# Last node layer in split f32r halves, and a join in four parts

## What was changed

- The last layer's f32 matmuls become three f32r products each of split halves (high x high, low x high, high x low). VectorE masks off the low bits, ScalarE copies the result as the high half, GpSimd subtracts it for the low half.
- In `tensor_program` the last expert's first layer and both `expert2` come ahead of the first spread matmul; both expert pairs' part of the last layer comes at the end of the iteration.
- The edges are joined in four parts of 52 steps (80 loads each).
- The zeroing takes eight indirect writes a part (four of 64 rows, four of 128), during that part's own steps; its source is a buffer of its own, shared with the halves of y and `w5_t`.
- Nine row buffers instead of twelve; five buckets counted in a step instead of three.

```diff
-    SETS_OF_PART = (2, 3, 3)
+    SETS_OF_PART = (2, 2, 2, 2)
+    N_ZERO_WRITES = NSMALL + ENDS // 2
-        NATTR, NPAY, NROWS, NDEST, NTB, NSLOT, NXA, NIB = 3, 3, 12, 4, 4, 3, 3, 4
+        NATTR, NPAY, NROWS, NDEST, NTB, NSLOT, NXA, NIB = 3, 3, 9, 4, 4, 3, 3, 4
-                bucket_at.setdefault(at + b // 3, []).append((k, b))
-            at += -(-NB // 3) + 1
+                bucket_at.setdefault(at + b // 5, []).append((k, b))
+            at += -(-NB // 5) + 1
-            first = 2 if k == 0 else max(q for q in sizes_at if sizes_at[q][0] == k) + 1
-            last = min([q for q in sizes_at if sizes_at[q][0] == k + 1] + [parts[0][1] + 2])
-            for r in range(NZ):
-                ends_at.setdefault(first + r * (last - first) // NZ, []).append((k, r))
+            first, last = parts[k][0] + 4, parts[k][1] - 2
+            for r in range(N_ZERO_WRITES):
+                ends_at.setdefault(first + r * (last - first) // N_ZERO_WRITES, []).append((k, r))
-        U = {name: i for i, name in enumerate(("h1_0", "h1_1", "e1_0", "e1_1", "h2", "e1_2", "e2_0", "e1_3", "e2_1"))}
+        U = {name: i for i, name in enumerate(("h1_0", "h1_1", "e1_0", "e1_1", "h2", "e1_2", "e1_3", "e2_0", "e2_1"))}
...
+            def final_halves(g, halves, weights, first, done):
+                terms = ((0, 0), (1, 0), (0, 1))
+                for t in range(nt[g]):
+                    for i, (a, b) in enumerate(terms):
+                        mm = e.matmul(half(BO, t), halves[a][:, t * P:(t + 1) * P], weights[b], start=first and t % 2 == 0 and i == 0, stop=done and i == len(terms) - 1, skip_group_check=True)
+                return mm
...
+                    layer1(h, "e1_3", lambda a, k: we1[a][:, 3, k, :])
                     expert2(h, 0)
+                    expert2(h, 1)
                     e.wait_ge(s_w5_t, h + 1)
                     e.matmul(bank[BG][:, 0:w], spread_r[:, 0, :], w5_t[:, 0:w], start=True, stop=True).then_inc(s_spread, 1)
-                    layer1(h, "e1_3", lambda a, k: we1[a][:, 3, k, :])
-                    e.wait_ge(s_hid, hid_no(h, "h2"))
+                    e.wait_ge(s_h2_high, h + 1)
+                    e.wait_ge(s_h2_low, h + 1)
...
-                    final(h, h2, w3, True, False)
+                    final_halves(h, h2_halves, w3_halves, True, False)
                     final(h, w5_t, b3_r[:], False, False)
-                    e.wait_ge(s_mul, 2 * h + 1)
-                    final(h, e2[:, 0, :], we3[:, 0, :], False, False)
                 if light:
                     e.wait_ge(s_xn, g + 1)
...
                 if heavy:
-                    expert2(h, 1)
+                    e.wait_ge(s_mul, 2 * h + 1)
                     e.matmul(bank[BG][:, 0:w], spread_r[:, 1, :], w5_t[:, 0:w], start=True, stop=True).then_inc(s_spread, 1)
...
                 if heavy:
-                    e.wait_ge(s_mul, 2 * h + 2)
-                    final(h, e2[:, 1, :], we3[:, 1, :], False, True).then_inc(s_out_ps, 1)
+                    for q in range(2):
+                        e.wait_ge(s_e2_high, 2 * h + q + 1)
+                        e.wait_ge(s_e2_low, 2 * h + q + 1)
+                        mm = final_halves(h, [a[:, q, :] for a in e2_halves], [a[:, q, :] for a in we3_halves], False, q == 1)
+                    mm.then_inc(s_out_ps, 1)
...
+            def weighted(g, q):
...
+                e.tensor_tensor(e2[:, q, 0:w], e2r[:, q, 0:w], bank[BG][:, 0:w], ALU.mult).then_inc(s_mul, 1)
+                e.wait_ge(s_mul, 2 * g + q + 1)
+                e.tensor_scalar(e2_top[:, q, 0:w].bitcast(i32), e2[:, q, 0:w].bitcast(i32), HIGH_BITS, None, ALU.bitwise_and).then_inc(s_e2_top, 1)
...
+                e.activation(h2_halves[0][:, 0:n * P], h2_top[:, 0:n * P], ACT.Copy).then_inc(s_h2_high, 1)
...
+                e.tensor_tensor(h2_halves[1][:, 0:w], h2[:, 0:w], h2_top[:, 0:w], ALU.subtract).then_inc(s_h2_low, 1)
...
+                e.tensor_tensor(e2_halves[1][:, q, 0:w], e2[:, q, 0:w], e2_top[:, q, 0:w], ALU.subtract).then_inc(s_e2_low, 1)
```

More of the change, by code:

```diff
@@ L69, in gnn_ffn @@
     NZ = NSMALL + ENDS
+    N_ZERO_WRITES = NSMALL + ENDS // 2
     ZERO_ROWS = 64
-    assert NB + CL - 1 <= ZERO_ROWS
+    assert NB + CL - 1 <= ZERO_ROWS and ENDS % 2 == 0 and 2 * ZERO_ROWS == P
     ONES_AT = 3 * ED
@@ L91, in sem @@
             return ctx.enter_context(nc.semaphore(name))
-        NATTR, NPAY, NROWS, NDEST, NTB, NSLOT, NXA, NIB = 3, 3, 12, 4, 4, 3, 3, 4
-        s_w, s_src, s_src_g, s_src_rest, s_zero_ends = sem("s_w"), sem("s_src"), sem("s_src_g"), sem("s_src_rest"), sem("s_zero_ends")
+        NATTR, NPAY, NROWS, NDEST, NTB, NSLOT, NXA, NIB = 3, 3, 9, 4, 4, 3, 3, 4
+        s_w, s_src, s_src_g, s_src_rest, s_zero_ends, s_ends_up = sem("s_w"), sem("s_src"), sem("s_src_g"), sem("s_src_rest"), sem("s_zero_ends"), sem("s_ends_up")
         s_attr = [sem(f"s_attr{i}") for i in range(NATTR)]
@@ L127, in gnn_ffn @@
         s_out_ps, s_o = sem("s_out_ps"), sem("s_o")
+        s_late_top, s_late_high, s_late_low = sem("s_late_top"), sem("s_late_high"), sem("s_late_low")
+        s_h2_top, s_h2_high, s_h2_low = sem("s_h2_top"), sem("s_h2_high"), sem("s_h2_low")
+        s_e2_top, s_e2_high, s_e2_low = sem("s_e2_top"), sem("s_e2_high"), sem("s_e2_low")
         w_all = sb("w_all", list(weights.shape), f32)
@@ L150, in gnn_ffn @@
         we1 = [w[:, K * SH1:].rearrange("p (e k m) -> p e k m", e=E_, k=K) for w in w1_halves]
-        yt_halves = [sb(f"yt_{half}", [P, K, TN * P], f32r) for half in ("high", "low")]
+        held = sb("held", [P, Z * ROW // 2], f32r)
+        yt_halves = [held[:, i * K * TN * P:(i + 1) * K * TN * P].rearrange("p (k t) -> p k t", k=K) for i in range(2)]
         HIGH_BITS = -(1 << 12)
@@ L159, in gnn_ffn @@
         spread_r = sb("spread_r", [P, E_ // 2, P], f32r)
-        w5_t = sb("w5_t", [P, TN * P], f32r)[:]
         iota_row = sb("iota_row", [P, P], f32)
@@ L175, in gnn_ffn @@
         SUMS = (NB + 1) * BW
-        sums_all = sb("sums", [P, max(SUMS, Z * ROW // 2)], f32)
-        sums = sums_all[:, 0:SUMS]
+        sums = sb("sums", [P, SUMS], f32)
         offs = sb("offs", [1, sum(n_ch)], i32)
@@ L181, in gnn_ffn @@
         last_load = sb("last_load", [1, 1], f32)
-        ARENA = 33980
+        ARENA = 27200
         arena = sb("arena", [P, ARENA], f32)
@@ L211, in gnn_ffn @@
         blocks_to = carve([NGM], f32)
-        zeros_row = carve([NGM], f32)
+        zeros_row = carve([max(NGM, G)], f32)
         place = cnt_i.bitcast(f32)
@@ L231, in gnn_ffn @@
         SM = max(SETS_OF_SORT)
+        w3_top_at = top[0]
         sort_u = [carve([G * SM], u16, GP) for _ in range(2)]
@@ L239, in gnn_ffn @@
         iota_16 = carve([BLOCK * P], f16)
-        slot_hot = [carve([TS, BLOCK * P], f16) for _ in range(NSLOT)]
+        SLOTS = NSLOT * TS * BLOCK * P // 2
+        with nc.sbuf_tensor("slots", [P, SLOTS], f32) as slots:
+            slot_hot = [slots[:, i * SLOTS // NSLOT:(i + 1) * SLOTS // NSLOT].bitcast(f16).rearrange("p (t c) -> p t c", c=BLOCK * P) for i in range(NSLOT)]
+        late = sb("late", [P, 2 * (OUT + E_ // 2 * OUT) + 6 * TN * P], f32r)
+        w3_halves = [late[:, i * OUT:(i + 1) * OUT] for i in range(2)]
+        we3_halves = [late[:, (2 + 2 * i) * OUT:(4 + 2 * i) * OUT].rearrange("p (q m) -> p q m", q=2) for i in range(2)]
+        h2_halves = [late[:, 6 * OUT + i * TN * P:6 * OUT + (i + 1) * TN * P] for i in range(2)]
+        e2_halves = [late[:, 6 * OUT + (2 + 2 * i) * TN * P:6 * OUT + (4 + 2 * i) * TN * P].rearrange("p (q t) -> p q t", q=2) for i in range(2)]
+        w3_top = arena[:, w3_top_at:w3_top_at + OUT]
+        we3_top = arena[:, w3_top_at + OUT:w3_top_at + 3 * OUT].rearrange("p (q m) -> p q m", q=2)
+        assert w3_top_at + 3 * OUT <= top[0]
         begun = [carve([GS, P], f16) for _ in range(NSLOT)]
@@ L300, in gnn_ffn @@
         e2 = carve([2, TN * P], f32)
+        e2_top = carve([2, TN * P], f32)
+        h2_top = carve([TN * P], f32)
         lg = carve([TN, E_], f32)
@@ L316, in gnn_ffn @@
         w5 = carve([TN, 3, 3, E_ + 1], f32)
+        w5_t = held[:, 2 * K * TN * P:(2 * K + 1) * TN * P]
         o = [carve([TN, D], f32) for _ in range(2)]
@@ L338, in in_pairs @@
             return a.rearrange("p t (c u) -> p t c u", u=2)
-        zsrc = sums_all[:].bitcast(bf16)
+        zsrc = held[:].bitcast(bf16)
         idx_f = iota_chunk[0:GP, 0:G]
@@ L407, in gnn_ffn @@
         for k in range(NPARTS):
-            first = 2 if k == 0 else max(q for q in sizes_at if sizes_at[q][0] == k) + 1
-            last = min([q for q in sizes_at if sizes_at[q][0] == k + 1] + [parts[0][1] + 2])
-            for r in range(NZ):
-                ends_at.setdefault(first + r * (last - first) // NZ, []).append((k, r))
+            first, last = parts[k][0] + 4, parts[k][1] - 2
+            for r in range(N_ZERO_WRITES):
+                ends_at.setdefault(first + r * (last - first) // N_ZERO_WRITES, []).append((k, r))
```

(94 more changed lines are left out.)

3 lines of the change are left out of this document (added).

## The computation

```python
x1 = layernorm(x)                                            # (12500, 256)
t = relu(edge_attr @ W_time.T + b_time)                      # (212500, 64)
mean = segment_sum(t, src) / maximum(counts, 1)              # per node
fused = relu(concat(relu(x1 @ W_down.T + b_down), mean) @ W_fusion.T + b_fusion)
x = x + x1 + fused @ W_up.T + b_up
y = layernorm(x)
shared = relu(relu(y @ sW1 + sb1) @ sW2 + sb2) @ sW3 + sb3   # 256 -> 256 -> 128 -> 256
expert[e] = relu(relu(y @ eW1[e] + eb1[e]) @ eW2[e] + eb2[e]) @ eW3[e] + eb3[e]   # 4 experts: 128, 64, 256
gates = softmax(y @ gW + gb); take the two largest, softmax them again
out = x + shared + sum over the two experts of weight * expert
```

## The kernel as it stood

| | |
|---|---|
| median of three runs | 2563.49 us |
| the profiled execution, its span | 2575.55 us, 2573.8 us |
| busy: PE, PEld, DVE, ACT, POOL | 86%, 71%, 71%, 51%, 45% |
| L640, the one-hot matmuls of the join, 16416 of them in 304 loads | 330.8 + 327.5 us |
| L740, f32 matmuls of the last layer, 588 instructions | 141.3 us |
| L1049, additions into the sums, 912 | 259.1 us |
| L1579, scatters of rows, 832 | 1032.9 us on POOL's side |
| chain of waits: PE, ACT, DVE, DMA | 62%, 9%, 5%, 5% |
| mean granted clock | 0.947 |

### Its profile

How to read it: one execution, slowest core, us unless ns; L and a number is a source line. 1 busy time by engine, 2 the same in 40 slices (tenths; PEclk the granted TensorE clock), 3 DMA queues, 4 the chain that set the end, 5 groups by cost and what they waited for, 6 DMA issues and landing times.

```text
span 2573.8 us, 76661 instructions
## 1 busy us (share of the span) xinstructions
PE 2215.4 (86%) x28677; PEld 1837.4 (71%) x28677; DVE 1817.7 (71%) x5490; ACT 1318.1 (51%) x2834; POOL 1154.0 (45%) x944
## 2 busy tenths in 40 slices
PE   5767776788888888889999889978887999999999
PEld 2645654577777777778888778868886777777776
DVE  9856694466887666778777666759997676666665
ACT  2656675666666666666666666630000444444443
POOL 0766686656666665666656656640000111111110
PEclk7979897899999999989999999989998999999999
DMA  2363443545555555456666666647774111111111
GB/s 72 105 162 107 128 118 110 153 154 151 174 169 163 170 159 161 131 176 186 181 186 181 190 175 179 184 146 211 208 216 132 38 56 46 47 56 56 38 56 34
DMA packets 244428, 345.08 MB, mean 134 GB/s; under 512 B 34526, under 2 KB 218516, under 8 KB 243352
## 3 DMA queue, kind: packets, MB, share of 16 engines
q1 hardware_dynamic: 201252, 228.85, 31.8%
q0 software_dynamic: 42576, 110.49, 12.9%
q10 hardware_dynamic: 234, 0.85, 0.1%
HBM read 200.79 MB, written 186.38 MB: 150 GB/s over the span
## 4 chain that ended last, share of the span: by engine, by line
PE 62%; ACT 9%; issue 9%; another core or an unknown queue 7%; DVE 5%; DMA 5%; DVEq 1%; POOL 1%; SPq 0%; ACTq 0%; POOLq 0%
PE moved L611 14%; PE bank L640 12%; PE bank L727 8%; PE bank L597 6%; PE moved L740 5%; PE bank L615 4%; DMA arena<-table 3%; ACT arena L1389 3%; ACT arena L1383 3%; PE bank L735 2%; PE bank L767 2%; PE bank L811 2%; PE bank L624 2%; DVEq L1032 1%
## 5 line engine op out<-in xcount | busy, mean ns | idle before, releaser
L1579 POOL DMA_INDIRECT table<-arena x832 | 1032.9, 1241 | 632.5 <-ACT arena L1389 354.4
L1389 ACT ACTIVATE arena<-moved 128x588 bf16<-128x588 f32 x832 | 544.8, 662 | 259.1 <-PE moved L611 134.1
L611 PE MATMUL moved<-arena 128*128 128x196 bf16 x4992 | 615.6, 260 | 43.8 <-ACT arena L1389 35.3
L611 PEld LDWEIGHTS moved<-arena 128*128 128x128 f16 x4992 | 463.4, 101 | 141.4 <-ACT arena L1389 66.2
L1383 ACT ACTIVATE arena<-bank 128x512 f32<-128x512 f32 x624 | 372.8, 597 | 296.0 <-remote 138.2
L1049 DVE TENSOR_TENSOR sums<-sums,bank 128x130 f32 x912 | 259.1, 284 | 331.4 <-PE bank L640 231.6
L1127 DVE TENSOR_TENSOR arena<-arena 128x3072 f16<-128x3072 f16 x208 | 364.5, 1752 | 154.0 <-PE moved L611 86.3
L640 PE MATMUL bank<-arena 128*128 128x65 bf16 x8208 | 330.8, 195 | 57.6 <-issue 33.7
L640 PE MATMUL bank<-arena,w_all 128*128 128x65 bf16 x8208 | 327.5, 194 | 46.3 <-issue 33.4
L640 PEld LDWEIGHTS bank<-arena 128*128 128x128 bf16 x8208 | 299.0, 99 | 74.7 <-issue 53.2
L640 PEld LDWEIGHTS bank<-arena,w_all 128*128 128x128 bf16 x8208 | 296.7, 98 | 61.6 <-issue 50.6
(11 more groups left out here) (230 smaller groups left out, 2961.7 us busy)
## 6 DMA issues: line engine op xcount, KB each, us to landing
arena<-table SPq DMA_DIRECT2D x304, 441.0 KB
arena<-in_attr SPq DMA_DIRECT2D x208, 144.0 KB
table<-arena POOLq DMA_INDIRECT x832
x_ln<-arena SPq DMA_DIRECT2D x98, 128.0 KB
arena<-in_x SPq DMA_DIRECT2D x97, 128.0 KB
arena<-x_ln SPq DMA_DIRECT2D x24, 512.0 KB, 4.8
out_rows<-arena SPq DMA_DIRECT2D x24, 512.0 KB, 3.3
fused_node<-arena SPq DMA_DIRECT2D x98, 32.0 KB
```

The source lines that it names most:

```text
L611: mm = e.matmul(moved8[:, 4 * (n % 2) + h, 0:PW], slot_hot[s % NSLOT][:, t, h * P:(h + 1) * P], upper(s, 0, PW)[:, t, :], start=j == 0, st ...
L1389: e.activation(row_buf[n % NROWS], moved8[:, 4 * (n % 2):4 * (n % 2) + 3, 0:PW], ACT.Copy).then_inc(s_rows, 1)
L1579: e.indirect_dma_start(out=tables[k], out_offset=bass.IndirectOffsetOnAxis(ap=dest[s % NDEST][:, a:a + 1], axis=0), in_=row_buf[n % NROWS] ...
```

## On the chip

The edit cost 3.1% of the run time.

The changed kernel takes 2651.8 us (median of ten, 2642.24 to 2657.18) against 2569.57 us for the kernel before beside it: ratio 1.0306, 95% interval 1.0275 to 1.0336. It is 3.1% slower, outside the predicted range of 2538 to 2600 us. Each ratio here is an estimate over all runs with its interval, and can differ by up to 0.3% from the quotient of the two medians.

The account below looks back on a forecast made before the run. The prediction took TensorE to bound the kernel in both the edge loop and the node stage. Its terms, join -30, node layer +27 and 4 more, summed as 2563 - 30 + 27 + 4 = 2564, say 2566 us, range 2538 to 2600.

Parts of the forecast that it names:

- +1.1 us a group: Node stage: net of cheaper products (0.9 us less) and idle of about 1.2 and 0.8 us; +27 us over 24.5 groups.
- The join gives 30 us net: Edge join: shorter tail 70 us less, longer loop 36 us more, size count and bucket counting about 4 us; net -30 us.
- The tail's 70 us: Tail joining the last part: 80 loads instead of 112, at 2.17 us a load, 70 us less.
- The loop's term: Edge loop: 240 loads instead of 192, idle time absorbing perhaps two thirds; 48 x 0.75 = 36 us more.
- 4 us for the bucket counting: Edge join: third size count and denser bucket counting cost about 4 us; the final sum also has a +4.
- Nine row buffers and spread zeroing writes cost near nothing: Edge join: fewer, spread zeroing writes and nine row buffers claimed to cost near nothing.
- Three f32r products are cheaper than one f32 matmul, 0.9 us a group: Last layer in the node stage: three times, 5.2 us becomes 9 x 0.48 = 4.3 us, 0.9 us less a group.
- The copies of the transposes are uncovered, 1.2 us a group: Before the gate matmuls: layer two no longer hides ScalarE's two 0.59 us copies; TensorE idles about 1.2 us.
- The transposes wait 0.8 us for VectorE, which needs about 2.8 us for product, mask and normalizing: Before the transposes: they come 2.0 us after the first spread instead of 5.7, VectorE needs about 2.8; 0.8 us idle.
- the size forecast for order and halves together: Whole node stage, new order with f32r products of halves: +1.1 us x 24.5 groups = +27 us.
- A wait costs its own length: Node stage, unstated: TensorE's idle of about 1.2 and 0.8 us a group is added as it stands, without a clock term.
- The strongest way to slower: Edge loop: each added load costs its full 2.17 us, 104 us instead of 36, about 2630 us; slower by over 1% had 0.25.

## Looking back

### Why the prediction was wrong

**The main cause.** The change makes the kernel 3.1% slower (ratio 1.0306) because the node stage takes 94 us more (603.8 to 697.6 us); the new join is no part of that (alone it gives 0.9916). TensorE, which did not wait in this stage before, now waits twice in every group of four tiles, 1.60 and 0.94 us, and behind these waits its granted clock stands at 0.50 for about six microseconds. Most of this comes from how the halves are made, and of that from GpSimd's part (shown in the old order, and in part in the new), not from the matmuls.

The ratios to the kernel before show it: the new join alone 0.9916; with the new order of the node stage 1.0016; with the halves as well 1.0306. In this order of steps the order costs 1.0% and the halves 2.9%. The other way round, the halves in the old order (1.0389) cost 4.8%, and the new order then takes 0.8% back. In the old order, moving the halves' three subtractions from GpSimd to VectorE took the kernel from 1.0389 to 1.0017 and a group from 27.70 to 24.70 us. In the new order, holding GpSimd's first subtraction until the rows are normalized took it from 1.0306 to 1.0194. GpSimd's part can cost in three ways: its subtraction takes 1.38 us where VectorE's takes 0.69, it holds up the VectorE instruction beside it, and its bias addition, queued behind, comes to lie on VectorE's masks of y. How the cost divides among the three was not measured.

**How it turns into time.** An estimate per group, before to after: 23.6 us; two idle stretches of TensorE, 1.60 + 0.94 = +2.5; about 5.0 us of half clock (73 of 400 windows of 1 us lay below 0.75, so 0.18 of 27.3 us), half of which is lost, +2.5; cheaper products, 3 x (1.73 - 1.42) = -0.9. That gives 27.7 against 27.3 measured. The forecast had +1.1 us a group, with 2.0 us of idle time and nothing for the clock; measured was +3.7. So the clock is the larger part of what it missed. Filler matmuls in the two idle stretches, which add work and take away no wait, brought the kernel from 1.0306 to 1.0199 and the clock from 0.91 to 0.98.

**Step by step.**

- *The join gives 30 us net.* Near in sum, but by errors that cancel: 27 us by the traces, 22 us with the join alone (2549.57 against 2571.69). The tail's 70 us came out at 71. The loop's term was too small: 74 us from the first load on, for 48 more loads and the 24 zeroing writes that moved there, instead of 40. And 30 us came back where nothing was forecast, ahead of the first load, where 28 of the 36 zeroing writes are gone. Whether the writes or the buckets counted in another rhythm gave them was not tried. The sum also counts 4 us for the bucket counting twice, which changes nothing in the outcome.
- *Nine row buffers and spread zeroing writes cost near nothing.* Not told apart from the rest of the join.
- *Three f32r products are cheaper than one f32 matmul, 0.9 us a group.* Right: 0.93 us. It was the lower of two readings of one row, where the f32 pass before still ran into the first product.
- *The copies of the transposes are uncovered, 1.2 us a group.* The mechanism was right, the wait 0.94 us in every group between 2050 and 2550 us. With f32 in the new order this is the one long wait, and the order costs 1.0%, about 26 us. That this is the size forecast for order and halves together is chance.
- *The transposes wait 0.8 us for VectorE, which needs about 2.8 us for product, mask and normalizing.* This step failed. It took the durations of the kernel before and priced GpSimd's subtraction beside VectorE at nothing. From product to the end of the normalizing it is 3.4 us, and the wait is 1.60 us. With GpSimd's first subtraction held until the rows are normalized, the normalizing took 405 to 415 ns an instruction again, the wait was 0.64 us, and the kernel came to 1.0194.
- *A wait costs its own length.* This was never said but stood in the sum, which has no term for the clock, and it is the dearer failure: about 2.5 us a group by the estimate above. Behind 2.5 us of idle the same 16 gate matmuls took 3.43 us instead of 1.71. The rows of this stage in the kernel before show full clock only, as TensorE never rests there. But elsewhere the same trace shows a lower one: 0.84 in its first 500 us, where TensorE idles 147 us.
- *The strongest way to slower was a dearer loop, 2630 us.* The loop was dearer in part, 74 us where this rival had 104 and the sum 40, but the shorter tail and the earlier first load made it up. The loss came from the other half of the change.

The first explanation after the result, that the order was to blame, fell as well: with the old order and the halves kept the kernel took 2668.14 us, against 2571.69 us for the kernel before beside it.

The Trainium skill, GPSIMD Engine Reference, section 1 (Specifications), says that GpSimd shares its SBUF interfaces with VectorE, with contention for VectorE instructions in a two-port mode or with two SBUF inputs. The traces agree for two operands: VectorE's subtraction of two SBUF operands went from 0.69 to 1.65 us, while the product with one operand in PSUM stayed at 0.69. The mask, which has one SBUF operand, went from 0.42 to 2.57; by the Trainium skill it would have to run in a two-port mode, which no row here shows. The Trainium skill's TensorE: Matmul & The Clock Gate ("What's actually happening") gives 1.2 GHz for an idle engine and 2.4 for a busy one; the granted clock of 0.50 and 1.00 agrees, and here it fell behind stretches of 1.60 and 0.94 us that lay within one group.

**What stays open.** VectorE's subtractions were tried in the old order only; what they would give in the new order is not shown. In the old order the halves with VectorE's subtractions are still 1.0% above the new join with f32 (1.0017 against 0.9916), though their matmuls are cheaper. The trace has waits of 0.75 and 0.3 us a group there and a clock that falls in part of the groups; how the 1.0% divides was not tried. The steps from 0.9916 to 1.0016 and from 1.0389 to 1.0017 also go from one chip to another, each ratio being taken to the kernel before on its own chip; the times of a group, 23.6 to 25.03 us and 27.70 to 24.70 us, go the same way.

### What to carry to other kernels

When a matmul is made cheaper by splitting its operands, price the chain that makes the halves (here product, mask, copy, subtraction, over three engines) at the place where the matmul waits for it, not the matmul alone. Work moved to GpSimd is not free time found: look at what VectorE does in the same microseconds, and at what stood in GpSimd's queue behind it. And where TensorE has run without rest, the first idle stretches cost more than their length.

### What the runs showed of the hardware

- A VectorE mask of 128x512 f32 takes 0.42 us alone and up to 2.60 us while GpSimd adds 128x1024 f32; GpSimd's addition stretches from 2.36 to 2.80 us. A VectorE product of the same shape with one operand in PSUM, beside the same addition, is not slowed (0.69 us in both cases).
- f32r matmuls of 256 columns, each with its own weights, run at 0.118 us from start to start at full clock (twelve in 1.42 us). From the trace of the kernel before, 0.12 or 0.165 could be read.
- Behind two idle stretches of 1.60 and 0.94 us a group the granted clock stood at 0.50 for about six microseconds (73 of 400 windows of 1 us below 0.75). With one stretch of 0.94 us a group it fell too, in part of the groups (21 of 400). Ten filler matmuls a group brought the mean from 0.91 to 0.98 and made the kernel about 1% faster.
